# Five propagation steps of a graph layer: sums brought to nodes by unit-matrix transposes, with the join of two halves done on VectorE

## The chip, the cores and the metric

The kernel runs on one core of one Trainium2 chip. The metric is the device time of one launch in microseconds (us), the median over repeated runs. An engine profile of one execution is at hand; its own time is given beside its span below.

## What is computed

Two graph layers run over 6250 nodes with 48 features and 200000 edges. The first one (edge gates, messages, a sum per source node, a layer norm) is not touched by the change. The second is a propagation with self loops, five steps long:

```python
deg = segment_sum(ones, col)                  # loops included
dinv = where(deg > 0, rsqrt(deg), 0)
w = dinv[row] * dinv[col]
def step(h, _):
    m = segment_sum(w[:, None] * h[row], col)
    return (1.0 - ALPHA) * m + ALPHA * x      # ALPHA = 0.8
h = scan(step, x, length=5)
...
x = x + _L1_gnn_ref(relu(layernorm(x)), edge_index)
```

## The kernel before

The first part of the program, up to about 2700 us, reads the edges in 200 halves of 1000, computes the first layer, and on the way counts how many edges lead from each node to each other one. The counts are kept in DRAM as small integers in an 8-bit float type (`counts`). The second part, `propagate_counts`, starts when the first layer is done, and lasts from about 2705 us to the end.

In `propagate_counts` a step of the propagation is a product of the count matrix with the node values. Nodes are numbered as 125 partitions (`TE`) times 50 tiles (`LO`), and the destinations are dealt with in 13 chunks of 4 tiles (`QT`; the last chunk has 2), so that there are 5 x 13 = 65 chunks in all, with 60 of four tiles and 5 of two, 250 tiles together. The value of each node is held twice in float16 (`y_parts`): a high part, and the remainder times 1024 (`LOW`), side by side, 96 columns. For one chunk TensorE runs 50 products at L1818, one for each source tile: the 96 columns of `y_parts` are the stationary operand, and 504 (in the last chunk 256) columns of counts stream past. They add up in one bank of `ps_prop`: 48 rows are the sums of the high parts, 48 rows those of the low parts, and the nodes lie along the free axis.

The sums have to come back to a layout with nodes on the partitions. ScalarE copies the bank to `sums_t` in SBUF (L1830). TensorE then runs `joined(n)`, which is called in the middle of the next chunk, after 12 of its 50 products (`COMBINE_AT`), so that ScalarE's copy has long been done. For every tile of the chunk there is one float32 matmul (L1796): 96 x 125 values of `sums_t` are the stationary operand and `join`, a 96 x 48 matrix made of a unit matrix above a unit matrix divided by 1024, streams past. The result in `ps_node` is high + low/1024 with nodes on 125 partitions.

VectorE follows with `update(s, c)`: L1846 adds the node's own value (`yn`, the self loop) to `ps_node`, L1849 multiplies by a factor of the node, L1855 (in the last step L1852) adds the constant part, and L1838 to L1840 split the new value in its high and low part for the next step. Each of these waits for the one before it (`link`). The matrix `join` is made on VectorE by three instructions at the start (L1858 to L1861), and TensorE waits for them once (`join_ready`).

The chunks of `counts` are streamed by SyncE into a ring of three buffers (`RING`); the first chunk of each step stays in SBUF. A load is issued when the products that used its buffer are done (`chunk_mm`). Nothing else sets the order: each engine's program is written out, and semaphores tie them together. TensorE's waits inside a chunk are for the chunk's load, for a free bank (`evicted`), in `joined` for ScalarE's copy and for VectorE's reading of `ps_node` two chunks ago (`node_read`), and in the first chunk of a step for the split values of the step before (`y_ready`).

Two lines of the unchanged first part are spoken of as well: `transpose_attr` (L805) transposes four float32 blocks of 125 x 80 with the unit matrix `ident` in each of the 200 halves, and `gates` (L827) runs four float32 matmuls just before it.

Of the kernel before, what the change touches and what calls it, by code (L numbers as in the profile page):

```python
# [11 lines left out]
ALU = mybir.AluOpType  # L12
# [3 lines left out]
P = 128  # L16
N = 6250
E = 200000
H = 48
# [3 lines left out]
TE = 125  # L23
# [27 lines left out]
def build(nc, x, src, dst, edge_attr, edge_weight, node_type, node_vec, W1, b1, W2, b2, emb, adaptW,  # L51
# [19 lines left out]
    with ExitStack() as ctx:  # L71
# [539 lines left out]

        env = locals()
        branches(flag_i[0:1, 1:2], propagate_counts(nc, env), propagate_edges(nc, env))


# [1101 lines left out]
def propagate_counts(nc, env):  # L1717


    sem, link, bc = env["sem"], env["link"], env["bc"]  # L1720
    counts, xn, hn, dinv, out, free_idx, part_idx = (env[k] for k in ("counts", "xn", "hn", "dinv", "out", "free_idx",
                                                                      "part_idx"))
    mine = ExitStack()

    def sb(name, shape, dt=F32):
        return mine.enter_context(nc.sbuf_tensor(name, shape, dt))
# [6 lines left out]
    BANKS, TBUFS = 4, 3  # L1733
    COMBINE_AT = 12
    HI, LOW = 16.0, 1024.0
# [6 lines left out]
    yn = sb("yn", [TE, LO, H])  # L1742
    scale = sb("scale", [TE, 2, LO])
    t1, t2 = sb("t1", [TE, QT, H]), sb("t2", [TE, QT, H])
    sums_t = sb("sums_t", [2 * H, TBUFS, CD])
    join, join_low = sb("join", [2 * H, H]), sb("join_low", [2 * H, H])
    part_less = sb("part_less", [P, 1])
    ps = mine.enter_context(nc.psum_tensor("ps_prop", [P, BANKS, 512], F32))
    ps_node = mine.enter_context(nc.psum_tensor("ps_node", [P, 2, 512], F32))
    kept_in = [sem(f"kept_in{i}") for i in range(KEPT)]  # L1750
    chunk_in = [sem(f"chunk_in{i}") for i in range(RING)]
    chunk_mm, evicted, join_mm, node_read, y_ready, out_ready, out_stored, join_ready = (
        sem("chunk_mm"), sem("evicted"), sem("join_mm"), sem("node_read"), sem("c_y_ready"), sem("c_out_ready"),
        sem("c_out_stored"), sem("join_ready"))

    def tiles(c):
        return min(QT, LO - QT * c)
# [4 lines left out]
    def groups(c):  # L1762
        return (CD * c + TE * tiles(c) + GN - 1) // GN - first_group(c)

    def streamed(s, c):
        return s * (NC - KEPT) + c - KEPT
# [22 lines left out]
    def tensor(t):  # L1789
        def joined(n):  # L1790
            c = n % NC
            t.wait_ge(evicted, n + 1)
            if n >= 2:
                t.wait_ge(node_read, n - 1)
            for i in range(tiles(c)):
                m = t.matmul(ps_node[0:TE, n % 2, H * i:H * i + H], sums_t[:, n % TBUFS, TE * i:TE * i + TE], join[:, :],  # L1796
                             start=True, stop=True)
            m.then_inc(join_mm, 1)

        t.wait_ge(join_ready, 1)  # L1800
        for s in range(K):
            for c in range(NC):
                n, w = s * NC + c, GN * groups(c)
                if c < KEPT:
                    t.wait_ge(kept_in[c], 16)
                    source = kept[0:TE, c, 0:groups(c), :, :]
                else:
                    m = streamed(s, c)
                    t.wait_ge(chunk_in[m % RING], 16 * (m // RING) + 16)
                    source = chunk[0:TE, m % RING, 0:groups(c), :, :]  # L1810
                if n >= BANKS:
                    t.wait_ge(evicted, n - BANKS + 1)
                for j in range(LO):
                    if j == COMBINE_AT and n > 0:
                        joined(n - 1)
                    if c == 0 and j % QT == 0:
                        t.wait_ge(y_ready, s * NC + j // QT + 1)
                    m = t.matmul(ps[0:2 * H, n % BANKS, 0:w], y_parts[:, s % 2, j, :], source[:, :, j, :],  # L1818
                                 start=(j == 0), stop=(j == LO - 1))
                m.then_inc(chunk_mm, 1)  # L1820
        joined(K * NC - 1)

    def scalar(a):
# [9 lines left out]
    def vector(v):  # L1833
        def split(par, q, n):

            at = slice(q, q + n)
            hi, lo = (y_parts[:, par, at, H * k:H * k + H] for k in range(2))
            link(v.tensor_copy(hi, yn[:, at, :]))  # L1838
            link(v.tensor_tensor(t1[:, 0:n, :], yn[:, at, :], hi, ALU.subtract))
            v.tensor_scalar(lo, t1[:, 0:n, :], LOW, None, ALU.mult).then_inc(y_ready, 1)  # L1840

        def update(s, c):
            n, k, last = s * NC + c, tiles(c), s == K - 1
            at = slice(QT * c, QT * c + k)
            v.wait_ge(join_mm, n + 1)  # L1845
            v.tensor_tensor(t2[:, 0:k, :], ps_node[0:TE, n % 2, 0:H * k].rearrange("p (j f) -> p j f", f=H), yn[:, at, :],  # L1846
                            ALU.add).then_inc(node_read, 1)
            v.wait_ge(node_read, n + 1)
            link(v.tensor_tensor(t2[:, 0:k, :], t2[:, 0:k, :],  # L1849
                                 scale[:, int(last), at].unsqueeze(2).to_broadcast([TE, k, H]), ALU.mult))  # L1850
            if last:
                v.tensor_tensor(yn[:, at, :], t2[:, 0:k, :], more[:, at, :], ALU.add).then_inc(out_ready, 1)  # L1852
                v.wait_ge(out_ready, c + 1)
            else:
                link(v.tensor_tensor(yn[:, at, :], t2[:, 0:k, :], more[:, at, :], ALU.add))  # L1855
                split(1 - s % 2, QT * c, k)

        link(v.tensor_scalar(part_less[:, :], part_idx[:, :], float(H), None, ALU.subtract))  # L1858
        link(v.tensor_scalar(join_low[:, :], free_idx[0:2 * H, 0:H], part_less[0:2 * H, :], 1.0 / LOW, ALU.is_equal,
                             ALU.mult))  # L1860
        v.scalar_tensor_tensor(join[:, :], free_idx[0:2 * H, 0:H], part_idx[0:2 * H, :], join_low[:, :], ALU.is_equal,  # L1861
                               ALU.add).then_inc(join_ready, 1)
        link(v.tensor_tensor(scale[:, 0, :], dinv[:, :], dinv[:, :], ALU.mult))
        link(v.tensor_scalar(scale[:, 0, :], scale[:, 0, :], 1.0 - ALPHA, None, ALU.mult))
        link(v.tensor_scalar(scale[:, 1, :], dinv[:, :], (1.0 - ALPHA) / HI, None, ALU.mult))
        link(v.tensor_tensor(yn[:, :, :], hn[:, :, :], bc(dinv[:, :]), ALU.mult))
        link(v.tensor_scalar(yn[:, :, :], yn[:, :, :], HI, None, ALU.mult))
        for c in range(NC):
            split(0, QT * c, tiles(c))
        link(v.tensor_scalar(more[:, :, :], yn[:, :, :], ALPHA, None, ALU.mult))  # L1870
        for s in range(K):
            if s == K - 1:
                link(v.scalar_tensor_tensor(more[:, :, :], hn[:, :, :], ALPHA, xn[:, :, :], ALU.mult, ALU.add))
            for c in range(NC):
                update(s, c)

    def gpsimd(p):
        pass
    mine.close()
    return {"sync": sync, "gpsimd": gpsimd, "tensor": tensor, "scalar": scalar, "vector": vector}  # L1880


# [25 lines left out]
```

## Time and profile before

| what | us |
|---|---|
| median of 3 runs | 3437.58 (3437.50 to 3439.73) |
| the profiled execution, its own time | 3441.1 |
| its span, first to last instruction | 3439.3 |
| first product of the propagation (L1818) starts | 2715.8 |
| TensorE busy in the whole span | 2712.7 (79%) |
| VectorE busy in the whole span | 2601.0 (76%) |

The span is the time from the first to the last instruction that the profile shows; the execution's own time is 1.8 us more. The busy shares are averages over two very different parts. Before about 2700 us VectorE is busy nearly all of the time; in the propagation VectorE is idle most of the time, and TensorE is not.

### The profile page before, as it was taken

The page shows a single profiled execution, that of the slowest core. Times are in us where ns is not written, and L with a number is a line of the kernel's source. Part 1 is how long each engine was busy: PE and PEld are TensorE (multiplying, and loading weights), DVE is VectorE, ACT ScalarE, POOL GpSimd, SP SyncE. Part 2 cuts the span into 40 slices and gives each one's busy share as a digit, 9 for nine tenths or more (in the row PEclk, how much of TensorE's full clock was granted, in tenths as well). Part 3 has the DMA queues.
Part 4 walks back from the last instruction along what each step waited for, and adds up shares of the span by engine and source line. Part 5 has one row for each costly group of instructions (what it writes and reads, how often), then busy time and mean ns, then how long its engine had stood idle before and what let it go on. Part 6 is the DMA issues. An engine that isn't in the chain of part 4 may idle for free. (4 is left out here: it accounts for less than half of the span.)

```text
span 3439.3 us, 81603 instructions
## 1 busy us (share of the span) xinstructions
PE 2712.7 (79%) x18523; PEld 1854.2 (54%) x18523; DVE 2601.0 (76%) x9570; ACT 2079.8 (60%) x4987; POOL 1652.7 (48%) x1677
## 2 busy tenths in 40 slices
PE   2337888888787777788887788757775499999999
PEld 1225556665555555556665555546664266666666
DVE  6749999999999999999999999979998611111110
ACT  1038888888888888888888888867775000000000
POOL 4427777777777777777777777750000000000000
PEclk9769999999999999999999999975555699999999
DMA  9955544444444544544444444435453476666765
GB/s 289 413 154 119 119 117 120 121 117 122 116 122 117 121 119 116 123 116 121 119 120 120 117 122 115 114 97 143 143 147 92 188 281 246 275 252 245 283 249 198
DMA packets 364716, 552.64 MB, mean 161 GB/s; under 512 B 177474, under 2 KB 336371, under 8 KB 351600
## 3 DMA queue, kind: packets, MB, share of 16 engines
q1 hardware_dynamic: 266975, 442.64, 43.1%
q10 hardware_dynamic: 43797, 60.81, 5.1%
q0 software_dynamic: 53856, 48.03, 4.5%
q8 instruction: 53, 0.87, 0.1%
q14 instruction: 35, 0.29, 0.0%
HBM read 410.00 MB, written 141.24 MB: 160 GB/s over the span
## 5 line engine op out<-in xcount | busy, mean ns | idle before, releaser
L772 POOL DMA_INDIRECT msg_tab<-msg,target x1600 | 1566.0, 979 | 508.6 <-issue 376.3
L838 PE MATMUL ps_rows<-window,dst_t 128*128 128x168 bf16 x4800 | 459.4, 253 | 306.8 <-DVE msg L1090 304.5
L1818 PE MATMUL ps_prop<-chunk,y_parts 125*96 125x504 fp8e4 (+1 forms) x3000 | 622.4, 367 | 0.0
L942 ACT ACTIVATE gate<-ps_gate,adapt_cw,edge_cols 125x48 f32<-125x48 f32 x1600 | 517.1, 398 | 126.7 <-DVE adapt_cw L1126 105.5
L838 PEld LDWEIGHTS ps_rows<-window,dst_t 128*128 128x128 bf16 x4800 | 378.6, 105 | 362.8 <-DVE msg L1090 358.2
L1114 DVE TENSOR_SCALAR code_hot<-code_iota,code_in 128x400 bf16<-128x400 f16 x1800 | 517.5, 323 | 0.0
L1818 PEld LDWEIGHTS ps_prop<-chunk,y_parts 125*96 125x96 f16 x3000 | 361.2, 123 | 237.2
L1846 DVE TENSOR_TENSOR t<-ps_node,yn 125x192 f32<-125x192 f32 (+1 forms) x65 | 22.7, 350 | 586.8 <-PE ps_node L1796 586.8
L1120 DVE SCALAR_TENSOR_TENSOR junk_z<-free_idx,ztype,ps_rows 125x119 bf16<-125x119 f32 x1600 | 459.7, 334 | 0.2 <-DVE ztype L1102 0.2
L1830 ACT ACTIVATE sums_t<-ps_prop 96x500 f32<-96x500 f32 (+1 forms) x65 | 36.9, 567 | 697.6 <-PE ps_prop L1818 697.6
L868 PE MATMUL ps_count<-code_hot,hi_hot 128*128 128x400 bf16 x1800 | 411.1, 337 | 6.3 <-DVE code_hot L1114 4.5
L964 ACT ACTIVATE off_code<-code_iota,code_in 128x400 bf16<-128x400 f16 x600 | 339.9, 665 | 88.8 <-DVE hi_in L797 88.8
L970 ACT ACTIVATE code_hot<-off_code,ones_col 128x400 bf16<-128x400 bf16 x600 | 333.4, 618 | 23.7
L868 PEld LDWEIGHTS ps_count<-code_hot,hi_hot 128*128 128x128 bf16 x1800 | 245.9, 143 | 162.6 <-ACT slab L953 115.4
L953 ACT ACTIVATE slab<-ps_count 128x400 fp8e4<-128x400 f32 x600 | 307.1, 512 | 9.9 <-PE ps_count L868 4.8
L917 PE MATMUL ps_rows<-parts_in,code_hot 128*128 128x147 bf16 x1400 | 189.1, 320 | 107.3 <-DVE parts_in L1180 107.3
L917 PEld LDWEIGHTS ps_rows<-parts_in,code_hot 128*128 128x128 bf16 x1400 | 163.9, 156 | 134.3 <-issue 134.3
L827 PE MATMUL ps_gate<-w_pair,hid 97*125 97x96 f32 x1600 | 228.9, 290 | 0.0
L811 PE MATMUL ps_mlp<-attr_t,w_pair 80*96 80x500 f32 x400 | 214.6, 618 | 4.2 <-ACT attr_t L927 4.0
L827 PEld LDWEIGHTS ps_gate<-w_pair,hid 97*125 97x125 f32 x1600 | 211.7, 207 | 0.0
L868 PE MATMUL ps_mlp<-code_hot,hi_hot 128*128 128x400 bf16 x600 | 147.0, 354 | 55.2 <-ACT hid L933 55.2
L1141 DVE TENSOR_TENSOR hi_hot<-hi_iota,hi_in 128x1500 bf16<-128x1500 bf16 x200 | 186.5, 932 | 0.0
(237 smaller groups left out, 4166.4 us busy)
## 6 DMA issues: line engine op xcount, KB each, us to landing
chunk<-counts SPq DMA_DIRECT2D x55, 3150.0 KB, 10.0
dst_keys<-dst_rows SPq DMA_DIRECT2D x200, 250.0 KB
hi_keys<-hi_rows SPq DMA_DIRECT2D x200, 244.1 KB
parts_in<-msg_tab SPq DMA_DIRECT2D x400, 118.8 KB, 2.5
counts<-slab ACTq DMA_DIRECT2D x200, 200.0 KB
attr<-in_edge_attr_dram SPq DMA_DIRECT2D x200, 156.2 KB
msg_tab<-zeros SPq DMA_DIRECT2D x24, 1225.0 KB, 29.9
msg_tab<-msg,target POOLq DMA_INDIRECT x1600
```

Of the source, the lines that this page charges most:

```text
L772: p.indirect_dma_start(msg_tab[i], bass.IndirectOffsetOnAxis(ap=target[:, par, i:i + 1], axis=0), msg[:, par, i, :], None).then_inc(scatte ...
L827: m = t.matmul(ps_gate[0:TE, 2 * H * k:2 * H * k + 2 * H], hid[:, par, TE * k:TE * k + TE], w2_pair[:, :], start=True, stop=True)
L838: m = t.matmul(ps_row[:, g, GW * (i % RB):GW * (i % RB + 1)], dst_t[:, par, TE * i:TE * i + P], window[:, par, k, :], start=(k == 0), stop ...
L868: m = t.matmul(ps_bank(k)[:, 0:GN * LO], hi_hot[:, par, :, i], code_hot[:, par, i, :], start=(i % GT == 0), stop=(i % GT == GT - 1))
L917: m = t.matmul(ps_row[:, j % 2, 0:3 * (H + 1)].rearrange("p (k f) -> p k f", k=3), hot_nodes[:, u % RING, :, i] if i < WIDE else hot_last[ ...
L942: m = a.activation(gate[:, par, i, 0:H], ps_gate[0:TE, H * i:H * i + H], ACT.Identity, bias=adapt_cw[:, par, i:i + 1], scale=cw_c[:, bass. ...
L953: a.activation(slab[:, par, k, :], ps_bank(k)[:, 0:GN * LO], ACT.Copy, saturate=False).then_inc(slab_sb, 1)
L964: m = a.activation(off_code[:, i, :], code_iota[:, :], ACT.Square, bias=code_in[:, par, HG - 1, i:i + 1], scale=-1.0)
L970: m = a.activation(code_hot[:, par, (HG - 1) * GT + i, :], off_code[:, i, :], ACT.Relu, bias=ones[:, :], scale=-1.0)
L1114: return v.tensor_scalar(code_hot[:, par, i, :], code_iota[:, :], code_in[:, par, i // GT, i % GT:i % GT + 1], None, ALU.is_equal)
L1120: m = v.scalar_tensor_tensor(junk_z[:, i, :], free_idx[0:TE, 0:NEL], ztype[:, par, i:i + 1], ps_row[0:TE, g, GW * (i % RB) + H + 1:GW * (i ...
L1818: m = t.matmul(ps[0:2 * H, n % BANKS, 0:w], y_parts[:, s % 2, j, :], source[:, :, j, :], start=(j == 0), stop=(j == LO - 1))
```

## The change

For each tile `joined` transposes `sums_t` with the 96 x 96 corner of the unit matrix `ident`, which the program has already, in place of the float32 matmul with `join`. `ps_node` then holds 96 values for a node, high sums and low sums apart. VectorE joins them: a first instruction computes low/1024 + `yn`, a second adds high, where there was one addition. `join` and what made it go, with the semaphore.

```diff
-    join, join_low = sb("join", [2 * H, H]), sb("join_low", [2 * H, H])
-    part_less = sb("part_less", [P, 1])
+    ident = env["ident"]
...
             for i in range(tiles(c)):
-                m = t.matmul(ps_node[0:TE, n % 2, H * i:H * i + H], sums_t[:, n % TBUFS, TE * i:TE * i + TE], join[:, :],
-                             start=True, stop=True)
+                m = t.transpose(ps_node[0:TE, n % 2, 2 * H * i:2 * H * i + 2 * H],
+                                sums_t[:, n % TBUFS, TE * i:TE * i + TE], ident[0:2 * H, 0:2 * H])
             m.then_inc(join_mm, 1)
 
-        t.wait_ge(join_ready, 1)
...
             v.wait_ge(join_mm, n + 1)
-            v.tensor_tensor(t2[:, 0:k, :], ps_node[0:TE, n % 2, 0:H * k].rearrange("p (j f) -> p j f", f=H), yn[:, at, :],
-                            ALU.add).then_inc(node_read, 1)
+            high, low = (ps_node[0:TE, n % 2, 0:2 * H * k].rearrange("p (j b f) -> p j b f", b=2, f=H)[:, :, b, :]
+                         for b in range(2))
+            link(v.scalar_tensor_tensor(t2[:, 0:k, :], low, 1.0 / LOW, yn[:, at, :], ALU.mult, ALU.add))
+            v.tensor_tensor(t2[:, 0:k, :], t2[:, 0:k, :], high, ALU.add).then_inc(node_read, 1)
             v.wait_ge(node_read, n + 1)
...
-        link(v.tensor_scalar(part_less[:, :], part_idx[:, :], float(H), None, ALU.subtract))
-        link(v.tensor_scalar(join_low[:, :], free_idx[0:2 * H, 0:H], part_less[0:2 * H, :], 1.0 / LOW, ALU.is_equal,
-                             ALU.mult))
-        v.scalar_tensor_tensor(join[:, :], free_idx[0:2 * H, 0:H], part_idx[0:2 * H, :], join_low[:, :], ALU.is_equal,
-                               ALU.add).then_inc(join_ready, 1)
         link(v.tensor_tensor(scale[:, 0, :], dinv[:, :], dinv[:, :], ALU.mult))
```

## Rows read from the trace of the kernel before

**Rows 1.** The page: busy time of each engine, and the last chain by line.

```profile
PE 2712.7 (79%) x18523; PEld 1854.2 (54%) x18523; DVE 2601.0 (76%) x9570; ACT 2079.8 (60%) x4987; POOL 1652.7 (48%) x1677
...
PE ps_prop L1818 19%; PE ps_node L1796 1%; DMA edge_cols<-counts 0%; SPq L512 0%; ACT sums_t L1830 0%; DVE t L1849 0%; DVE t L1846 0%; DVE yn L1852 0%; SPq L514 0%; DVEq L1845 0%
```

**Rows 2.** The chain of waits, 2789 to 2812 us: start, duration (us), what.

```profile
2789.93 10.63 PE ps_prop L1818 x50
2800.56 0.81 PE ps_node L1796 x8
2801.37 10.63 PE ps_prop L1818 x50
```

**Rows 3.** Stretches: us, busy us (instructions) of each engine, granted clock, DMA.

```profile
1507.28:1507.80 0.52, 0.52 (x6) 0.33 (x5) 0.49 (x2) 0.00 (x0) 0.52 (x1) 1.00 0.19 49
...
2715.80:2721.20 5.40, 5.40 (x13) 2.65 (x14) 4.95 (x20) 0.00 (x0) 0.00 (x0) 0.50 0.93 401
2731.00:3434.00 703.00, 702.72 (x3689) 442.90 (x3687) 114.84 (x349) 36.16 (x64) 0.00 (x0) 1.00 0.65 256
```

**Rows 4.** Line L1796, whole span: durations in ns, minimum/median/maximum.

```profile
L1796 PEld LDWEIGHTS ps_node<-join,sums_t x500: 183/189/190, 2731.6 to 3434.5; 96*125 96x125 f32 x167
L1796 PE MATMUL ps_node<-join,sums_t x500: 207/272/308, 2731.8 to 3434.5; 96*125 96x48 f32 x167
```

**Rows 5.** The timeline, 2798 to 2804 us: start, duration, engine, line, what.

```profile
2800.19 1.06 PEld L1796 LDWEIGHTS ps_node<-join,sums_t 96*125 96x125 f32 x8
2800.40 0.97 PE L1796 MATMUL ps_node<-join,sums_t 96*125 96x48 f32 x8
...
2803.27 0.26 DVE L1840 TENSOR_SCALAR y_parts<-t 125x192 f16<-125x192 f32 x1
```

**Rows 6.** The timeline of PEld from 2800.395 us on: the same group without its first load.

```profile
2800.40 0.84 PEld L1796 LDWEIGHTS ps_node<-join,sums_t 96*125 96x125 f32 x7
```

**Rows 7.** The timeline of PE, 1506.3 to 1507.9 us, in the first part of the program.

```profile
1506.39 1.05 PE L827 MATMUL ps_gate<-w_pair,hid 97*125 97x96 f32 x8
1507.28 0.59 PE L805 MATMUL ps_mlp<-ident,attr 125*80 125x125 f32 x4
1507.80 0.34 PE L856 MATMUL ps_rank<-cum,one_row 1*128 1x400 f16 x1
```

**Rows 8.** The timeline of PE at 1507.866 us: the last of the four transposes alone.

```profile
1507.60 0.27 PE L805 MATMUL ps_mlp<-ident,attr 125*80 125x125 f32 x1
```

**Rows 9.** Line L805, whole span.

```profile
L805 PE MATMUL ps_mlp<-ident,attr x800: 267/269/415, 222.9 to 2258.1; 125*80 125x125 f32 x160
```

**Rows 10.** The timeline of PE at 1500.5 us: a passage between matmuls that are no transposes.

```profile
1500.19 0.33 PE L868 MATMUL ps_count<-code_hot,hi_hot 128*128 128x400 bf16 x1
1500.45 0.34 PE L849 MATMUL ps_rank<-stream_row,cap_row 1*128 1x400 bf16 x1
```

**Rows 11.** VectorE's groups from 2700 us on, shapes apart: busy us, mean ns, idle before.

```profile
L1846 DVE TENSOR_TENSOR t<-ps_node,yn 125x192 f32<-125x192 f32 x60 | 21.5, 358 | 562.9 <-PE ps_node L1796 562.9
...
L1866 DVE TENSOR_TENSOR yn<-hn,dinv 125x2400 f32<-125x2400 f32 x1 | 2.7, 2657 | 0.0
L1873 DVE SCALAR_TENSOR_TENSOR edge_cols<-hn,xn 125x2400 f32<-125x2400 f32 x1 | 2.6, 2649 | 0.0
```

**Rows 12.** The chain of waits from 3427 us to the end.

```profile
3434.18 0.65 PE ps_node L1796 x4
...
3434.92 0.27 DVE t L1846
...
3435.22 0.27 DVE t L1849
...
3435.51 0.26 DVE yn L1852
```

**Rows 13.** DMA issues, 2740 to 3420 us: count, size, median us to landing.

```profile
chunk<-counts SPq DMA_DIRECT2D x52, 3150.0 KB, 9.9
```

**Rows 14.** The chain of waits at the start of the propagation.

```profile
2705.65 10.06 DMA edge_cols<-counts
```

More of the change, by code:

```diff
@@ L1751, in propagate_counts @@
     chunk_in = [sem(f"chunk_in{i}") for i in range(RING)]
-    chunk_mm, evicted, join_mm, node_read, y_ready, out_ready, out_stored, join_ready = (
+    chunk_mm, evicted, join_mm, node_read, y_ready, out_ready, out_stored = (
         sem("chunk_mm"), sem("evicted"), sem("join_mm"), sem("node_read"), sem("c_y_ready"), sem("c_out_ready"),
-        sem("c_out_stored"), sem("join_ready"))
+        sem("c_out_stored"))
     def tiles(c):
```

## The prediction

> **What bounds the kernel now.** The page comes first, for the shares: TensorE and VectorE are both busy over three quarters of the span [rows 1], which decides nothing, since the two parts of the program have different limits. The last chain does: followed back from the end it is TensorE's product L1818 and, with 1% of the span, L1796 [rows 1]. So the time that this change can touch lies in the propagation, and there I read the chain of waits through one period. A chunk is 50 products in 10.63 us, then the group at L1796 in 0.81 us, then the next 50, with nothing between: one chunk every 11.44 us [rows 2]. The stretches confirm it: TensorE is busy for 702.72 of 703.00 us at a granted clock of 1.00, while VectorE has 114.84 and ScalarE 36.16 us of work [rows 3]. A microsecond taken from TensorE here is a microsecond off the end, as long as VectorE and the loads keep up.
>
> Then the group itself. The 250 float32 matmuls appear as 500 weight loads and 500 matmuls [rows 4], so every call is two of each. A group of four tiles is eight loads and eight matmuls [rows 5]. The first load begins at 2800.19, before the group's first matmul at 2800.40 [rows 5]: it is fetched while a product of the chunk still streams. Loads two to eight take 0.84 us from the start of the first of them to the end of the last, which itself takes 0.189 [rows 4, 6], so they follow each other every (0.84 - 0.19)/6 = **0.109 us**. That rhythm makes the 0.81: seven periods are 0.76, and 0.05 is left for the passages. The group is paced by its loads of 125 float32 columns, not by the 48 columns that stream.
>
> **The change part by part.**
>
> *TensorE.* Each matmul call becomes one transpose call. Does that issue one load or two? L805 answers: four transposes in each of 200 halves are 800 calls, and the trace has 800 matmuls [rows 9], one for each call; the float32 matmuls just before them, L827, are 8 for four calls [rows 7]. So half of the loads go: 250 in all.
>
> What is the period of those that stay? No row has a transpose with 125 stationary and 96 streaming columns, so I take it between two neighbours. L827 has 125 stationary and 96 streaming float32 columns, though as a plain matmul: eight starts from 1506.39 to the next line at 1507.28 [rows 7], 0.111 us each. L805 is a transpose with 80 and 125: from 1507.28 to the start of its fourth at 1507.60 [rows 7, 8], 0.107 each. Both are within 2% of the 0.109 of L1796. I take 0.109, because the new transposes keep L1796's stationary operand, and L827 shows that 96 streaming columns in place of 48 don't lengthen the rhythm. The group of four then needs three periods instead of seven behind the hidden first load: 0.81 - 4 x 0.109 = 0.37 us. Over all 250 tiles that is 250 x 0.109 = **27.25 us less**.
>
> Two bounds on it. Below: if the load is not what paces L805 but its 125 streaming columns, then 96 columns could go in 96/125 x 0.107 = 0.082 us (an estimate from rows 7 and 8), and the three periods left are shorter by 3 x 0.027 = 0.08 us a group, 62.5 groups' worth 5 us; half of that at most is plausible, since the 125-column load is the same and paces L1796 now. Above: the last transpose of a group streams 96 columns where 48 streamed, some 0.04 us more by the same estimate, which at worst delays the chunk's next product in each of 65 groups, 2.6 us. I take nothing for either and keep both ends.
>
> *VectorE.* Each update gets one more instruction, 60 of 125 x 192 and 5 of 125 x 96. The price is that of the addition which is there, 0.358 us, with a strided read of the PSUM; and a scalar_tensor_tensor costs what a tensor_tensor does (2649 against 2657 ns on 125 x 2400) [rows 11]. With the 0.03 us that each linked step waits, an update is 0.4 us longer. It is covered: VectorE stands idle before L1846 for 562.9 us over 60 updates [rows 11], 9.4 us each, and its six instructions end at 2803.27 + 0.26, 3.1 us after the first matmul of the group [rows 5]; the next group comes 11 us later. The two places where someone waits for an update: at the change of steps TensorE needs the last chunk's split values for the products 48 and 49 of the next step's first chunk, while the update follows the group after product 12, so 36 products of 0.213 us [rows 2], 7.6 us, stand between, and 3.1 + 0.4 at most are used. If that cover were gone, the price would be 0.4 us at each of 4 changes of step. And `node_read`, which now comes one instruction later, is awaited by a group two chunks on. At the end there is no cover: the last update's chain of three additions of 0.27, 0.27 and 0.26 us behind the last group [rows 12] becomes four, **+0.29 us** with its gap; the last group's own 0.65 us loses two loads, which are among the 250.
>
> *The start.* Three small instructions and the wait for `join_ready` go. They cost nothing now: the first product waits for the load of the first chunk, 10.06 us from 2705.65 [rows 14], and VectorE makes `join` meanwhile. I put nothing.
>
> *The loads.* A faster TensorE asks for a chunk each 11.0 us instead of 11.44. A load takes 9.9 us from issue to landing [rows 13] and is issued nearly two chunks ahead of its use, so it neither queues behind the one before it nor comes late. Nothing again; had a load taken over 11.0 us, each chunk would wait for the difference.
>
> The sum: -27.25 + 0.29 = **-27.0 us**. The profiled execution has its own time of 3441.1 us, so that it would be 3414.1; the median of the three runs is 3.5 us below that execution, and with the same difference the median after is 3437.6 - 27.0 = **3410.6 us**, 0.8% less.
>
> **The rivals.**
>
> *A pause behind each group.* After the last transpose of L805 the next matmul starts at 1507.80, 0.20 us later and not 0.107 [rows 7, 8]. If leaving transposes costs those 0.095 us, 65 groups give back 6.2 us: 3416.8. Against it: L868 to L849, plain matmuls of 400 columns, are 0.26 us apart [rows 10], which is 0.09 more than 400 columns take at the 10.63/50/504 us a column of rows 2; in both cases the next operand has one partition, so that rather than the transpose looks like the cause. Chance 0.09.
>
> *No gain.* If a transpose with a stationary operand of 125 columns needs two periods, because it is two loads after all or because one load takes twice as long, a group stays at 0.81 us, and only the tail is added: 3437.9. The 800 for 800 at L805 speaks against it; that its load has 80 columns and not 125 leaves it open. Chance 0.03.
>
> *Transposes one after the other.* This one ends slower. A transpose's own duration is 0.269 us [rows 9]. If each had to end before the next load could begin, a group would be 4 x 0.269 = 1.08 us, 0.27 more than now, times 62.5 is 16.8 us and the tail: 3437.6 + 17.1 = 3454.7. It turns from gain to loss where one transpose holds TensorE for more than 0.81/4 = 0.20 us. Rows 7 and 8 speak against it: four starts within 0.32 us. Chance 0.02. The Trainium skill, page "TensorE: Matmul & The Clock Gate", Part 4, gives about 275 ns for a transpose in a kernel's context, and reckoned by that figure a group is 1.10 us and the change a loss; the trace shows the same duration here, but the starts overlap.
>
> *The clock.* If TensorE at work on transposes is taken for idle, the granted clock could fall behind each group. At 0.50, 13 products take 5.40 us [rows 3], 0.415 each against 0.213; such a stretch behind each of 64 groups is 64 x 13 x 0.202 = 168 us: 3579. Against it: the four transposes of L805 ran at a granted 1.00 [rows 3], and the matmuls behind them keep their pace [rows 7]. Chance 0.02. The same page and Part of the Trainium skill says that transposes do not count as busy for the clock in the way matmuls do; taken alone it speaks for this rival, and the 1.00 at L805 does not bear it out.
>
> **How the numbers follow.** The forecast has 0.84. Forecast and pause are both gains, 0.93. A measurement of this kernel tells about 0.2%, 7 us, from no change; "no gain" is inside that, 0.03, and the other two are losses, 0.04. The range takes in the forecast with half of the lower bound (3410.6 - 2.5, and about 2 us of spread between runs), the upper bound (3413.2) and the pause with it (3419.4): 3406 to 3420.
>
> **What would show it.** Right: the chain through a period reads 10.63 and about 0.37 us with four instructions at the transposes' line; 250 loads and 250 matmuls there; loads 0.109 us apart; chunk period 11.0 us; two VectorE instructions of about 0.36 us each behind a group, still idle some 8.5 us before; a clock of 1.00 throughout; loads of chunks still at about 9.9 us; one more 0.26 us step at the end. Wrong: a group of 0.47 us (pause), 0.8 (no gain), 1.1 (one after the other), products at 0.4 us (clock), or TensorE idle for a chunk's load.

## The result and the profile after

The changed kernel took 3413.09 us (median of 4 runs, 3409.79 to 3414.47), beside 3438.65 for the kernel before in the same comparison: a ratio of 0.9928, 95% interval 0.9915 to 0.9941. A second comparison gave 0.9922 (0.9909 to 0.9935; label a1_change_again below). The forecast was 3410.6 with a range of 3406 to 3420.

In the profiled execution the span went from 3439.3 to 3408.0 us. Those 31.3 us are not all the change's: the first product of the propagation starts at 2715.8 us before and at 2709.25 after, and nothing ahead of it was changed. From the first product to the end it is 3439.3 - 2715.8 = 723.5 us before and 3408.0 - 2709.25 = 698.7 after, **24.8 us less**, against a forecast of 27.0. This stretch, "the propagation" from here on, is what the experiments are compared by; in two profiles of the very same program it agreed to 0.2 us.

The chain of waits in a period after the change (start, duration, what), which answers to [rows 2]:

```profile
2769.21 0.41 PE ps_node L1795 x4
2769.62 10.63 PE ps_prop L1816 x50
2780.25 0.41 PE ps_node L1795 x4
```

The 50 products are as long as before; the group is 0.41 us instead of 0.81, with four matmuls in place of eight. One chunk takes 11.04 us instead of 11.44. The line of the transposes over the whole span answers to [rows 4]:

```profile
L1795 PEld LDWEIGHTS ps_node<-ident,sums_t x250: 183/189/190, 2724.7 to 3402.8; 96*125 96x125 f32 x125
L1795 PE MATMUL ps_node<-ident,sums_t x250: 247/271/348, 2724.9 to 3402.9; 96*125 96x96 f32 x125
```

Half of the loads are gone, 250 of 500, and one load is as long as it was (189 ns). The timeline of PE in one group, then its second and third transpose alone, then its last one:

```profile
2835.28 0.57 PE L1795 MATMUL ps_node<-ident,sums_t 96*125 96x96 f32 x4
...
2835.37 0.38 PE L1795 MATMUL ps_node<-ident,sums_t 96*125 96x96 f32 x2
...
2835.58 0.27 PE L1795 MATMUL ps_node<-ident,sums_t 96*125 96x96 f32 x1
2835.69 0.38 PE L1816 MATMUL ps_prop<-chunk,y_parts 125*96 125x504 fp8e4 x1
```

The starts are at 2835.28, 2835.37, then in steps of (2835.58 - 2835.37)/2 = 0.105, and the chunk's next product follows 0.11 behind the last transpose. So there is no pause on the way out. The only step that is new in size is the first, 0.09 us. In the kernel before the second matmul of a group starts 0.04 us after the first (2800.44 in its timeline, against 2800.40 in [rows 5]):

```profile
2800.44 0.38 PE L1796 MATMUL ps_node<-join,sums_t 96*125 96x48 f32 x2
```

The stretch of the propagation (us, busy us of PE, PEld, DVE, ACT, POOL, granted clock, DMA), VectorE's two instructions behind a group (busy us, mean ns, idle before), the loads of chunks, and the chain at the end, which answer to [rows 3, 11, 13, 12]:

```profile
2726.00:3400.00 674.00, 674.00 (x3411) 415.08 (x3410) 136.66 (x412) 35.85 (x63) 0.00 (x0) 1.00 0.68 266
...
L1847 DVE TENSOR_TENSOR t<-t,ps_node 125x192 f32<-125x192 f32 x60 | 21.2, 353 | 2.1
L1846 DVE SCALAR_TENSOR_TENSOR t<-ps_node,yn 125x192 f32<-125x192 f32 x59 | 21.1, 357 | 507.5 <-PE ps_node L1795 507.5
...
chunk<-counts SPq DMA_DIRECT2D x51, 3150.0 KB, 9.9
```

```profile
3402.74 0.47 PE ps_node L1795 x2
...
3403.30 0.27 DVE t L1846
...
3403.59 0.26 DVE t L1847
...
3403.88 0.27 DVE t L1849
...
3404.17 0.26 DVE yn L1852
```

TensorE is never idle and the granted clock is 1.00. VectorE's strided reads of PSUM cost what the plain ones did (357 and 353 ns), and it still waits 8.6 us before each join. The loads take 9.9 us as before. At the end one step of 0.29 us has come and 0.18 us of the last group has gone.

The sum closes: 60 groups of four tiles by 0.40 us are 24.0, five of two tiles by 0.18 are 0.9, the tail gives back 0.29, and the first 62 products, which begin at a granted clock of 0.50 in both profiles, were 0.34 us shorter in this execution (15.81 against 16.15 us in the two chains). That is 24.0 + 0.9 - 0.3 + 0.3 = 24.9.

### The profile page after: what moved, and what is told of

Read it like the earlier page. It is cut to its first block and busy times, and to the rows that moved or that the text cites. A ratio compares the mean times of both kernels' runs of the same rounds, so it can differ in the third digit from the quotient of the medians.

```text
span 3408.0 us, 81165 instructions
## 1 busy us (share of the span) xinstructions
PE 2699.0 (79%) x18273; PEld 1843.3 (54%) x18273; DVE 2622.1 (77%) x9632; ACT 2076.5 (61%) x4987; POOL 1643.5 (48%) x1677
## 5 line engine op out<-in xcount | busy, mean ns | idle before, releaser
L838 PE MATMUL ps_rows<-window,dst_t 128*128 128x168 bf16 x4800 | 473.4, 258 | 282.8 <-DVE msg L1090 282.6
L838 PEld LDWEIGHTS ps_rows<-window,dst_t 128*128 128x128 bf16 x4800 | 394.3, 107 | 335.7 <-DVE msg L1090 333.0
L1846 DVE SCALAR_TENSOR_TENSOR t<-ps_node,yn 125x192 f32<-125x192 f32 (+1 forms) x65 | 22.7, 350 | 537.9 <-PE ps_node L1795 537.9
L827 PE MATMUL ps_gate<-w_pair,hid 97*125 97x96 f32 x1600 | 234.0, 294 | 0.0
L827 PEld LDWEIGHTS ps_gate<-w_pair,hid 97*125 97x125 f32 x1600 | 217.4, 212 | 0.0
```

What stands on the lines that cost most here:

```text
L827: m = t.matmul(ps_gate[0:TE, 2 * H * k:2 * H * k + 2 * H], hid[:, par, TE * k:TE * k + TE], w2_pair[:, :], start=True, stop=True)
L838: m = t.matmul(ps_row[:, g, GW * (i % RB):GW * (i % RB + 1)], dst_t[:, par, TE * i:TE * i + P], window[:, par, k, :], start=(k == 0), stop ...
```

## The experiments

Each run gives one profile. The propagation's time is its span less the start of the first product. Ratios are to the kernel before in the same comparison, where a run was repeated; the row of the kernel before gives its median beside the change.

| run | group, us | propagation, us | median, us | ratio and interval |
|---|---|---|---|---|
| before | 0.81 | 723.5 | 3438.65 | |
| change | 0.41 | 698.7 | 3413.09 | 0.9928 (0.9915 to 0.9941) |
| a1_change_again | 0.41 | 698.9 | 3414.51 | 0.9922 (0.9909 to 0.9935) |
| e1_unit_matmul | 0.85 | 726.4 | 3440.29 | 1.0005 (0.9996 to 1.0014) |
| e2_twice | 0.85 | 726.5 | 3439.53 | 1.0004 (0.9994 to 1.0013) |
| e3_spread | 4 x 0.09 | 694.7 | 3412.33 | 0.9924 (0.9910 to 0.9937) |
| e4_vector_more | 0.41 | 699.9 | 3413.03 | 0.9936 (0.9918 to 0.9955) |
| e5_high_only | 0.56 | 716.9 | one run | |
| e6_matmul_spread | 4 x 0.15 | 712.4 | one run | |
| e7_join_kept | 0.41 | 698.9 | one run | |
| e8_rows_65 | 0.39 | 697.5 | one run | |
| e8_rows_64 | 0.57 | 717.2 | one run | |
| e9_matmul_48_rows | 1.00 | 743.9 | one run | |

**The change once more.** No edit.

> The changed kernel once more, unedited, for a narrower interval. Theory (the gain is four weight loads fewer per group of four tiles, at 0.109 us each, less 0.04 us by which the first transpose streams longer): from the first product of the propagation to the end of the span 698.7 us as in the profile at hand, against 723.5 before; group 0.41 us; ratio 0.9925 to 0.9935. Rival (part of the measured gain is the unchanged first part, which began its propagation 6.5 us earlier in that one profile): the propagation's own time stays 698.7, but the first product starts anywhere from 2709 to 2716 us, and the ratio comes out nearer to 0.995.

Its profiled execution took 3427.78 us, the longest of the six (3407.73 to 3427.78), yet the propagation was 698.9 us: the first product started at 2727.1. So the rival is right on one point, that the first part moves by more than most edits here are worth, and wrong on the ratio, which stayed at 0.992. Over the profiles of this study the first product starts anywhere from 2705.5 to 2743.7 us. What moves the first part was not pursued.

**Plain matmuls in place of the transposes.**

```diff
-                m = t.transpose(ps_node[0:TE, n % 2, 2 * H * i:2 * H * i + 2 * H],
-                                sums_t[:, n % TBUFS, TE * i:TE * i + TE], ident[0:2 * H, 0:2 * H])
+                m = t.matmul(ps_node[0:TE, n % 2, 2 * H * i:2 * H * i + 2 * H],
+                             sums_t[:, n % TBUFS, TE * i:TE * i + TE], ident[0:2 * H, 0:2 * H], start=True, stop=True)
```

> The transposes are issued as plain float32 matmuls with the same unit matrix, 96 columns; VectorE's join stays as in the change. Theory (two loads for each float32 matmul, 0.109 us a load): 500 loads, group 0.09 + 7 x 0.109 = 0.85 us, propagation about 698.7 + 60 x 0.44 + 5 x 0.22 = 726 us, so slower than the kernel before by about 2 to 3 us. Rival (the gain comes from dropping the join matrix and joining on VectorE, whatever TensorE's instruction is): group stays near 0.41 us and the time near 3412.

The chain of waits:

```profile
2760.04 0.85 PE ps_node L1795 x8
2760.89 10.63 PE ps_prop L1816 x50
```

Eight matmuls again, 0.85 us, and 726.4 us in all: the whole gain is gone, with VectorE's join in place. The 0.04 us above the 0.81 of the kernel before is there without any transpose, and of the two groups of matmuls only the streaming columns differ, 96 in place of 48. The timeline shows where it falls, one group first and then the same group without its first matmul:

```profile
2759.88 1.01 PE L1795 MATMUL ps_node<-ident,sums_t 96*125 96x96 f32 x8
2759.96 0.93 PE L1795 MATMUL ps_node<-ident,sums_t 96*125 96x96 f32 x7
```

The first step is 0.08 us, where the kernel before had 0.04; the steps behind it are 0.11 as there.

**Every transpose twice.**

```diff
+                for _ in range(2):
-                m = t.transpose(...)
+                    m = t.transpose(...)
```

> Each transpose is issued twice in a row into the same place. Theory (one load paces one transpose, 0.109 us each): 500 loads, group 0.09 + 7 x 0.109 = 0.85 us, propagation about 726 us, the same as with float32 matmuls. Rival (a transpose is paced by something else, such as its 96 columns at 0.085 us, and repeats are cheaper): group 0.41 + 4 x 0.085 = 0.75 us, propagation about 720 us.

```profile
2779.00 0.85 PE ps_node L1796 x8
2779.85 10.20 PE ps_prop L1817 x48
```

Eight transposes cost what eight halves of float32 matmuls cost, 726.5 against 726.4 us. So the gain lies in the number of load and matmul pairs, and what the operation is called doesn't matter. Loads and matmuls double together here, so this run does not tell which of the two sets the pace. The two spread runs below do: a matmul whose load is hidden takes 0.09 us with 96 columns and about 0.04 with 48, less than the 0.105 to 0.11 us of a step in a row, so that the load is what the step waits for.

**The transposes spread over four products.**

`joined` takes the number of one tile, waits only before the first tile of a chunk and signals behind the last.

```diff
...
-                    if j == COMBINE_AT and n > 0:
-                        joined(n - 1)
+                    if n > 0 and 0 <= j - COMBINE_AT < tiles((n - 1) % NC):
+                        joined(n - 1, j - COMBINE_AT)
```

> The four transposes of a group are no longer issued together: one goes behind product 12, one behind 13, one behind 14, one behind 15. Theory (only the first load of a group is hidden under a product, since the product streams 0.21 us; the streaming of 96 columns, 0.085 us, is what stays): each transpose adds about 0.085 us, a chunk adds 0.34 us in place of 0.41, propagation about 698.7 - 60 x 0.07 - 5 x 0.02 = 694.5 us, so 4 us faster than the change. Rival (each change between transposes and products costs a pause of its own, up to 0.095 us): a chunk adds up to 4 x 0.18 = 0.72 us, propagation about 717 us.

```profile
2774.35 0.09 PE ps_node L1796
2774.44 0.22 PE ps_prop L1818
2774.65 0.09 PE ps_node L1796
2774.74 9.99 PE ps_prop L1818 x47
```

Each transpose stands between two products and adds 0.09 us, the time that its 96 columns stream; its load is fetched under the product ahead (in the timeline one load starts at 2774.28, its transpose at 2774.49). The propagation is 694.7 us, 4.0 less than with the change, as expected to 0.2 us. In the medians (3412.33 against 3414.51 in the same comparison) 4 us do not stand out from the first part's spread, so that this version beats the change by its profile, and in the total the two can't be told apart.

**The float32 matmuls of the kernel before, spread the same way.** The same edit, in the kernel before.

> The kernel before (float32 matmuls with the join matrix), but its four calls go behind products 12, 13, 14 and 15 one by one. Theory (a load behind a product is hidden, the second load of the same call is not): a call costs about 0.05 + 0.11 = 0.16 us, a chunk 0.63 in place of 0.81 us, propagation about 723.5 - 60 x 0.18 = 712.5 us. Rival (what a group costs doesn't depend on where its calls stand): propagation 723.5.

```profile
2804.49 0.15 PE ps_node L1797 x2
2804.64 0.21 PE ps_prop L1820
2804.86 0.15 PE ps_node L1797 x2
2805.01 1.06 PE ps_prop L1820 x5
```

A call is 0.15 us, some 0.04 for the 48 columns of the first matmul and 0.11 for the second: of its two loads one is hidden and one isn't. The propagation is 712.4 us: 11 of the change's 25 us could be had by order alone, with the arithmetic as it was.

**More work for VectorE.**

```diff
             v.wait_ge(node_read, n + 1)
+            for _ in range(4):
+                link(v.tensor_scalar(t2[:, 0:k, :], t2[:, 0:k, :], 1.0, None, ALU.mult))
```

> The changed kernel, with four more VectorE instructions (a product with 1.0) in each update, behind the join. Theory (VectorE's work for a chunk is covered, and only the last update stands on the path): chunk period still 11.04 us, propagation 698.8 + 4 x (0.21 + 0.03) = 699.8 us. Rival (VectorE's extra work slows the chunks or the changes of step): 65 x 4 x 0.29 = 75 us if it is on the path in every chunk; 4 x 1 us if only at the changes of step.

```profile
2793.52 0.41 PE ps_node L1795 x4
2793.93 10.63 PE ps_prop L1816 x50
...
3406.60 0.22 DVE t L1850
...
3406.84 0.22 DVE t L1850
```

A chunk still takes 11.04 us, and the propagation is 699.9 us. The four additional instructions show only in the last update, 0.24 us each with their gaps. The cover that the prediction claimed for the join holds, at the changes of step too.

**The join matrix still built and awaited.** The three instructions at the start and TensorE's wait are put back, though nothing reads the matrix.

> The changed kernel, with the join matrix still built by the three instructions at the start and still waited for by TensorE, though nothing uses it. Theory (the start is bound by the load of the first chunk): the first product still starts 0.1 us after that load lands, propagation 698.8 us. Rival (the start of VectorE's chain counts): about 0.7 us more.

```profile
2705.42 10.05 DMA edge_cols<-counts
2715.47 0.09 issue
2715.57 4.83 PE ps_prop L1819 x11
```

The first product still starts 0.1 us after the load has landed, and the propagation is 698.9 us. The start costs nothing, as the prediction put it.

**Half of the rows.** This run was to test the 0.04 us, and told something else.

```diff
-                m = t.transpose(ps_node[0:TE, n % 2, 2 * H * i:2 * H * i + 2 * H],
-                                sums_t[:, n % TBUFS, TE * i:TE * i + TE], ident[0:2 * H, 0:2 * H])
+                m = t.transpose(ps_node[0:TE, n % 2, 2 * H * i:2 * H * i + H],
+                                sums_t[0:H, n % TBUFS, TE * i:TE * i + TE], ident[0:H, 0:H])
...
```

> Leaves out the low sums: only the 48 rows of the high sums are transposed, with a 48 x 48 unit matrix, and VectorE reads the high sums where it read the low ones. Loads stay at 125 columns, 48 columns stream instead of 96. Theory (the 0.04 us by which the group missed its forecast is the streaming of the first transpose, before the rhythm of the loads sets in): group 0.05 + 3 x 0.109 = 0.37 us, propagation 698.8 - 65 x 0.04 = 696.2 us. Rival (the 0.04 us is a pause of the transposes themselves): group stays 0.41 us, propagation 698.8.

```profile
2802.81 0.56 PE ps_node L1795 x4
2803.37 10.76 PE ps_prop L1816 x50
```

Neither came: the group grew to 0.56 us though less streams, and the 50 products to 10.76. The theory of the first step could not be judged here; the run with plain matmuls above and the one with 65 rows below bear it out. With 48 rows the transposes' operand covers 48 partitions, that of the products 125; with 96 rows nothing of the kind is seen. Three more runs took this apart.

**65 rows and 64 rows.** The same edit with 65 and with 64 in place of the 48.

> Leaves out most of the low sums: 65 of the 96 rows are transposed, with a 65 x 65 unit matrix, and VectorE reads the high sums where it read the low ones. Theory now (the run with 48 rows lost about 0.28 us a chunk because the operand of the transposes covers fewer partitions than that of the products, so that a load is not fetched ahead at either passage; with 96 rows there is no such loss; and 0.04 us of the change's group is the streaming of its first transpose): if the loss depends on the partitions in steps of 32, 65 rows count as 96, no pause, group 0.057 + 3 x 0.109 = 0.38 us and propagation 698.8 - 65 x 0.03 = 697.0 us. Rival (the loss grows with the missing rows, or comes with any float32 transpose below 96 rows): a loss between the two, propagation 705 to 717 us.

> As the run with 65 rows, with 64: one row and one column less. Theory (steps of 32 partitions, and 64 is on the other side): a load not fetched ahead at both passages, as with 48 rows: group about 0.57 us, the 50 products 10.76 us, propagation about 717 us, 20 us more than with 65 rows. Rival (the loss sets in elsewhere, or gradually): propagation within 1 us of that with 65 rows.

The chains of waits, 65 rows first, then 64:

```profile
2805.50 0.39 PE ps_node L1795 x4
2805.89 10.63 PE ps_prop L1816 x50
```

```profile
2804.32 0.57 PE ps_node L1795 x4
2804.89 10.76 PE ps_prop L1816 x50
```

And the weight loads of one group in the timelines of PEld, 65 rows first, then 64:

```profile
2964.73 0.12 PEld L1816 LDWEIGHTS ps_prop<-chunk,y_parts 125*96 125x96 f16 x1
2964.94 0.62 PEld L1795 LDWEIGHTS ps_node<-ident,sums_t 65*125 65x125 f32 x4
2965.48 0.61 PEld L1816 LDWEIGHTS ps_prop<-chunk,y_parts 125*96 125x96 f16 x4
```

```profile
2990.98 0.12 PEld L1816 LDWEIGHTS ps_prop<-chunk,y_parts 125*96 125x96 f16 x1
2991.49 0.51 PEld L1795 LDWEIGHTS ps_node<-ident,sums_t 64*125 64x125 f32 x4 [0.39 <-issue]
2992.07 1.01 PEld L1816 LDWEIGHTS ps_prop<-chunk,y_parts 125*96 125x96 f16 x6
```

One row less costs 19.7 us. With 65 rows the first load of the group starts 0.21 us after the load before it, under the last product, and the group is 0.39 us, between the 0.37 expected of 48 streaming columns and the 0.41 measured for 96; its second transpose starts 0.06 us after the first (2965.21 against 2965.15 in the timeline of PE). With 64 rows the load comes 0.51 us after the one before, with 0.39 us of idle time put down to "issue": it was not fetched ahead. So the loss has a sharp edge between 64 and 65 rows. These runs show it at this place only, with products of 125 partitions around; that it goes in steps of 32, as the expectations had it, is not shown. The streaming columns go from 65 to 64 as well; the next run separates the two.

**48 rows without transposes.** The kernel before, over the high sums alone.

```diff
-                m = t.matmul(ps_node[0:TE, n % 2, H * i:H * i + H], sums_t[:, n % TBUFS, TE * i:TE * i + TE], join[:, :],
+                m = t.matmul(ps_node[0:TE, n % 2, H * i:H * i + H], sums_t[0:H, n % TBUFS, TE * i:TE * i + TE], join[0:H, :],
```

> The kernel before, with its float32 matmuls over the 48 rows of the high sums alone (the low sums are left out); no transposes anywhere in the propagation. Theory (the pause belongs to the passage between operands of unlike partition counts, not to transposes): 0.28 us more for each chunk than before, group about 0.96 us and 50 products 10.76 us, propagation 723.5 + 65 x 0.28 = 741.7 us. Rival (the pause belongs to transposes): propagation 723.5 us.

```profile
2803.97 1.00 PE ps_node L1796 x8
2804.97 10.76 PE ps_prop L1818 x50
```

The loss is there without a transpose, so it belongs to the passage between operands. And 48 columns stream here as in the kernel before, which has 96 rows and no loss, so it comes with the rows and not with the columns. It is 0.19 + 0.13 = 0.32 us a chunk and not the 0.28 expected: that had been reckoned from the change's 698.8 us, where the run with 48 rows has to be set against the 696 that it would have had without a pause, (716.9 - 696.2)/65 = 0.32. With that, 723.5 + 65 x 0.32 = 744.3, and 743.9 was measured.

## Why the prediction was right, and where it was off

**TensorE sets the end.** Right: it has no idle time in the stretch, and what a group lost came off the propagation, 24.8 us against 24.9 summed. The median fell into the range too, but single executions of the changed kernel spread from 3407.7 to 3427.8 us with the first part, so the stage tells more than the median does.

**Half of the loads go, and a load's period is what counts.** Right: 250 loads for 250 calls, and the run with every transpose twice gives the time of the kernel with plain matmuls. Doubling the loads undoes the change.

**The group of 0.37 us.** This term was mis-sized, 0.37 against 0.41 measured, and with it 27.25 us against 24.9. The failing step is the one that set the streaming of 96 columns at nothing ("I take nothing for either"). It cost 2.35 us; the upper bound that was kept, 0.04 us a group and 2.6 us in all, covers it. That bound had the size right and the place wrong: it is the first transpose of the group and not the last. The 0.05 us that the prediction left "for the passages" is the first step, in which 48 columns stream for 0.04 us before the rhythm of the loads sets in; 96 columns take 0.09. The plain matmuls of 96 columns have the same longer step (0.08, and a group of 0.85 against 0.81), and 65 columns lie between, at 0.06.

Taking rows of L827 as a proof that the columns don't matter was the mistake. They stand behind the matmuls of L838, and the second of them starts 0.12 us after the first (1506.51 in the timeline, against 1506.39 in [rows 7]), a full period of the loads: they show the pace within a row of matmuls, and no first step of columns alone. That L805 agreed with the 0.109 may be luck. Its loads have 80 columns and 125 stream; at 0.09 us for 96 columns, 125 take some 0.11 (an estimate from the run with spread transposes), so its 0.107 can be the pace of its columns. No run here changes the columns of a load.

**VectorE.** Right in each part: two instructions at 0.36 us, covered in the chunks and at the changes of step, 0.29 us at the end. Four more instructions were covered as well.

**The start and the loads.** Right: 0.1 us from landing to first product with and without the join matrix, and 9.9 us a load.

**The rivals.** The pause behind a group did not come: the product follows the last transpose by 0.11 us. The prediction's ground for doubting it was that the passage [rows 7, 8] leads to an operand of one partition, and the runs with 64 and 65 rows fit that: a passage costs time with 64 partitions and none with 65. "No gain" and "one after the other" are excluded by the starts, 0.105 us apart. The granted clock stayed at 1.00 through the stretch with its groups of transposes. The Trainium skill, page "TensorE: Matmul & The Clock Gate", Part 4, says that transposes do not count as busy in the same way; that had no effect that these traces show, with dense products on either side of each group. A transpose lasts 271 ns here (median), but four start within 0.30 us, and the price of one is its distance to the next. The same Part of the Trainium skill gives about 275 ns for one; the trace agrees on the duration.

## What to carry to other kernels

The float32 matmuls of a few columns that stand in a row here are paid by their weight loads. For such a row, count LDWEIGHTS in the trace, not calls or columns, and multiply by the distance between their starts, not by their duration. Where small matmuls stand in a stream of long ones, try placing them one by one: here the load of each transpose was then hidden under the product ahead, and only its columns were paid. And when a forecast has an unmeasured first step in each of many groups, give it its own row or its bound, since a 0.04 us step taken in each group was nearly the whole error here.

## What the runs showed of the hardware that was not expected

In a row of such matmuls a load of 125 float32 columns follows the one before it every 0.105 to 0.11 us, whether 48, 65 or 96 columns stream and whether the matmul is a transpose or not. A float32 transpose issues one such load (250 for 250 calls) and a plain float32 matmul two (500 for 250).

Whether a load is fetched under the product ahead depends on how many partitions its operand covers. Next to products of 125 partitions, loads of 96 and 65 partitions started under the product, and loads of 64 and 48 did not; in and out that cost 0.32 us a chunk, of which 0.13 us showed in the products' own time (10.76 against 10.63 us). The Trainium skill, page "TensorE: Matmul & The Clock Gate", Part 3, says of its traces that a weight load overlaps with a matmul in flight only where the two use different row groups (blocks of rows of the array). In the same Part the Trainium skill names a second case in which a load is pulled ahead, when it targets a background weight buffer. Here loads of 65 and 96 partitions, which begin at the same partition as the product's 125, overlapped with it, so the row groups alone do not decide it, and the measurement stands; whether the second case applied no run here shows.

The first part of this program, which none of the runs touched, began the propagation at times up to 38 us apart between profiles. An edit worth 4 us is read from its stage, not from the total.
